# Moving three steps inside the software pipeline of a fused convolution kernel: the activation copy, the two split steps and the residual add

## The chip, the cores and the metric

The kernel runs on one core of a Trainium2 chip. Its engines are TensorE (PE, matrix products; PEld is its weight load), VectorE (DVE), ScalarE (ACT), GpSimd (POOL) and SyncE (SP), which here only issues DMA transfers. Each engine executes its own list of instructions strictly in order; the lists meet only through semaphores. The metric is the device time of one execution in microseconds, lower is better. The profile and its times are of this one core.

## The reference, cut to what matters

The input is `x` of shape 4 x 64 x 256 x 256 in float32. Two layers follow each other, each `x = x + layer(groupnorm(x))`. The change touches only the first of them, which is this (`_gn` is a group norm with 32 groups):

```python
def _L0_conv_ref(x, w_in, w_dw, fft_weight, w_out):      # HID = 170, P = 8
    h = jnp.einsum('oi,bihw->bohw', w_in, x)             # 64 -> 3 * 170 channels
    gate, x_sp, x_fr = jnp.split(h, 3, axis=1)
    sp = conv3x3_depthwise(x_sp, w_dw)
    f = jnp.fft.rfft2(blocks_8x8(x_fr)) * fft_weight
    fr = jnp.fft.irfft2(f)                               # back to the image
    fused = gelu(gate, exact) * (sp + fr)
    return jnp.einsum('oi,bihw->bohw', w_out, fused)

x = x + _L0_conv_ref(_gn(x), ...)
x = x + _L1_conv_ref(_gn(x), ...)                        # state space layer, not touched
```

## The kernel before, in words

For each of the 4 images (batch index `b`) the kernel runs layer 0 (`l0_pe`, `l0_act`, `l0_dve`, `l0_pool`, `l0_sp`, one function for each engine) and then layer 1 in four phases (`pa_*`, `pb_*`). Between them all engines meet. The change lies in `l0_act` and `l0_dve`.

Layer 0 works through an image in 64 tiles `t`; two tiles (left and right half) make a strip of 8 image rows `st = t // 2`. All buffers of a tile exist twice and alternate with `t % 2`. The order of work is written out by hand: each engine has one loop over `t`, whose body mixes steps of the tiles `t - 1`, `t`, `t + 1` and `t + 2`. What one tile passes through is:

- SP loads the raw strip into `raw` (L710).
- `p1` (ACT, L1067) writes `P[0]`, the leading part of the normalised tile in the reduced float format fp32r; `p2` (DVE, L1075) writes `P[1]`, the remainder. So a product with the pair has nearly full precision.
- SP copies both to `H`, shifted by one image row, with two DMAs from on-chip memory to on-chip memory (`load_h_rows`, L704). It waits for `p2`.
- `blocks` (ACT, L975, two instructions) gathers the tile into `xb` in blocks of 8 x 8. It waits for `p2` too.
- The spectral branch in four chunks `c`: `xs` (PE, L776, needs `xb`), `xf` (ACT, L933, PSUM to SBUF), `fs` (PE, L785, forward transform), `z` (DVE, L1085, times the weights). All four chunks of it pass through one PSUM bank, `ps[6]`, so `xs` of a chunk waits for `z` of the chunk before. Then `finv` and `finv42` (PE, L845, L856) transform back.
- The spatial branch for 128 of the 170 channels: `conv` on PE (L815 and L809, from `P`, `H` and `xb`). For the other 42, `pointwise` (PE, L829, from `H`; this is where PE waits for the DMA), `uc` (ACT, L961), and nine taps on DVE (`depthwise`, L1104 for the first, L1107 for the rest).
- The gates: `gate` and `gate42` (PE, L791, L836), `ge` and `ge42` (ACT, L939, L945). `fu`, `fu42` (DVE, L1093, L1113, L1116) join the branches; `fh42` (ACT, L953) and `fl42` (DVE, L1124) split the result of the 42 channels.
- `wout` (PE, L869, L872) is the output product, `x1` (DVE, L1139) adds the residual and writes `xo`, `bn` (DVE, L1151) takes the statistics of that for the next group norm. `gn1_dve` (DVE, L646) takes those of the next image. POOL rearranges `xo` (L1026), SP stores it.

SP's list for a strip is: wait for `x1` of its second tile, load a later raw strip (L710), store `xo` (L745), copy `H` of the next even tile (L704), wait for POOL, store the rearranged `xo` (L752, four DMAs), copy `H` of the next odd tile (L704), and in every second strip load a piece of the next image (L640). All of it is in one queue.

PE's list is not touched. In one pass of its loop it goes: `gate(t)`, `conv(t, 0)`, `finv(t, 0)`, `xs(t+1, 0)`, `conv(t, 1)` around `fs(t+1, 0)`, `xs(t+1, 1)`, `finv(t, 1)`, `gate42(t)`, `fs(t+1, 1)`, `pointwise(t+1)` 0 and 1, `xs(t+1, 2)`, `wout(t-1)`, `fs(t+1, 2)`, `pointwise(t+1, 2)`, part of `conv(t+1, 0)`, `xs(t+1, 3)`, `finv42(t)`, the next part of `conv(t+1, 0)`, `fs(t+1, 3)`.

Of the kernel before, what the change touches and what calls it, by code (L numbers as in the profile page):

```python
# [110 lines left out]
def build(nc, a, NB):  # L111
# [573 lines left out]
    def raw_here(e, b, st):  # L685
        e.wait_ge(sem[f"raw{st % 3}"], 32 * (RAWS[st % 3] * b + st // 3 + 1))
# [4 lines left out]
    def stv_there(e, b, st):  # L691
        e.wait_ge(sem[f"stv{st % 2}"], 64 * (16 * b + st // 2 + 1))
# [232 lines left out]
    def l0_act(e, b):  # L925
        def xf(t, c):
            if t >= NT:
                return
            n = 4 * t + c
            e.wait_ge(sem["xs"], 4 * NT * b + n + 1)  # L930
            if n >= 2:
                e.wait_ge(sem["fs"], 4 * NT * b + n - 1)
            e.activation(XF[n % 2][:], ps[6][:, 0:2 * HID], ACT.Copy).then_inc(sem["xf"], 1)  # L933

        def ge(t, i):
            e.wait_ge(sem["gate"], 2 * (NT * b + t) + i + 1)
            if t >= 2:
                e.wait_ge(sem["fu"], 2 * (NT * b + t - 2) + i + 1)
            e.activation(G[t % 2][:, i, :], ps[i][:], ACT.Gelu).then_inc(sem["ge"], 1)  # L939

        def ge42(t):
            e.wait_ge(sem["gate42"], NT * b + t + 1)
            if t >= 2:
                e.wait_ge(sem["fu42"], NT * b + t - 1)
            e.activation(G42[t % 2][:], ps[5][0:106, :], ACT.Gelu).then_inc(sem["ge42"], 1)  # L945

        def fh42(t):
            if t < 0:
                return
            e.wait_ge(sem["fu42"], NT * b + t + 1)  # L950
            if t >= 2:
                e.wait_ge(sem["wout"], NT * b + t - 1)
            e.activation(FP42[t % 2][0][:], F42[t % 2][:], ACT.Copy).then_inc(sem["fh42"], 1)  # L953

        def uc(t, k):
            if t >= NT:
                return
            e.wait_ge(sem["um"], 3 * (NT * b + t) + k + 1)
            if t >= 2 and k == 0:
                e.wait_ge(sem["tap"], 9 * (NT * b + t - 1))  # L960
            e.activation(U[t % 2][:, 3 * k:3 * k + 3, :].rearrange("c r w -> c (r w)"), ps[(0, 1, 5)[k]][0:106, 0:390],  # L961
                         ACT.Copy).then_inc(sem["uc"], 1)

        def blocks(t):
            if t >= NT:
                return
            e.wait_ge(sem["p1"], NT * b + t + 1)
            e.wait_ge(sem["p2"], NT * b + t + 1)
            if t >= 2:
                e.wait_ge(sem["fi"], 2 * (NT * b + t - 2) + 2)  # L970
            for p in range(2):
                hf = slice(64 * p, 64 * p + 64)
                dst = xb[t % 2][hf, :].rearrange("c (k r w) -> c r k w", k=8, r=8)
                src = P[t % 2][p][hf, 1:9, 1 - p:129 - p].rearrange("c r (k w) -> c r k w", w=16).bitcast(F32)
                ins = e.activation(dst, src, ACT.Copy)  # L975
            ins.then_inc(sem["xb"], 1)

        if not b:
            wp1(e, b)
            p1(e, b, 0)  # L980
        blocks(0)
        p1(e, b, 1)
        xf(0, 0)
        for k in range(3):
            uc(0, k)
        blocks(1)
        for c in range(1, 4):
            xf(0, c)
        for t in range(NT):
            ge(t, 0)  # L990
            ge(t, 1)
            xf(t + 1, 0)
            fh42(t - 1)
            xf(t + 1, 1)
            ge42(t)
            uc(t + 1, 0)
            uc(t + 1, 1)
            xf(t + 1, 2)
            p1(e, b, t + 2)
            uc(t + 1, 2)  # L1000
            xf(t + 1, 3)
            blocks(t + 2)
        fh42(NT - 1)

        e.wait_ge(sem["x1"], NT * (b + 1))
        stv_there(e, b, 29)
        for pw_ in range(2):
            dst, src = to_columns(31, 0, pw_)
            ins = e.activation(dst, src, ACT.Copy)
        ins.then_inc(sem["x1va"], 1)  # L1010
# [43 lines left out]
    def p1(e, b, t):  # L1054
        if t >= NT:
            return
        st, dt = divmod(t, 2)
        if dt == 0:
            raw_here(e, b, st)
        if t == 0:  # L1060
            e.wait_ge(sem["pad"], b + 1)
        if t == 62:
            e.wait_ge(sem["pad31"], b + 1)
        if t >= 2:
            e.wait_ge(sem["gate42"], NT * b + t - 1)
            h_there(e, b, t - 2)
        e.activation(P[t % 2][0][:], raw[st % 3][:, :, 128 * dt:128 * dt + 130], ACT.Identity, bias=nm).then_inc(sem["p1"], 1)  # L1067

    def l0_dve(e, own, b):
        def p2(t):  # L1070
            if t >= NT:
                return
            st, dt = divmod(t, 2)
            e.wait_ge(sem["p1"], NT * b + t + 1)
            e.scalar_tensor_tensor(P[t % 2][1][:], raw[st % 3][:, :, 128 * dt:128 * dt + 130], nm,  # L1075
                                   P[t % 2][0][:].bitcast(F32), ALU.add, ALU.subtract).then_inc(sem["p2"], 1)
# [18 lines left out]
        def depthwise(t, taps):  # L1095
            if t >= NT:
                return
            o = F42[t % 2][:].rearrange("c (a w) -> c a w", a=4)
            for i in taps:
                y, x = divmod(i, 3)  # L1100
                u = U[t % 2][:, y:y + 7:2, x:x + 128]
                if i == 0:
                    e.wait_ge(sem["uc"], 3 * (NT * b + t) + 3)
                    ins = e.tensor_scalar(o, u, wd[0:106, 0:1], None, ALU.mult)  # L1104
                else:
                    e.wait_ge(sem["tap"], 9 * (NT * b + t) + i)
                    ins = e.scalar_tensor_tensor(o, u, wd[0:106, i:i + 1], o, ALU.mult, ALU.add)  # L1107
                ins.then_inc(sem["tap"], 1)

        def fu42(t):  # L1110
            e.wait_ge(sem["fi42"], NT * b + t + 1)
            e.wait_ge(sem["tap"], 9 * (NT * b + t + 1))
            e.tensor_tensor(F42[t % 2][:], ps[4][0:106, :], F42[t % 2][:], ALU.add).then_inc(sem["ad"], 1)  # L1113
            e.wait_ge(sem["ad"], NT * b + t + 1)
            e.wait_ge(sem["ge42"], NT * b + t + 1)
            e.tensor_tensor(F42[t % 2][:], F42[t % 2][:], G42[t % 2][:], ALU.mult).then_inc(sem["fu42"], 1)  # L1116
# [10 lines left out]
        def x1(t):  # L1127
            if t < 0:
                return
            st, dt = divmod(t, 2)  # L1130
            e.wait_ge(sem["wout"], NT * b + t + 1)
            if st >= 2 and dt == 0:
                sth_there(e, b, st - 2)
                e.wait_ge(sem["x1v"], 32 * b + st - 1)
            for p in range(2):
                o = x1h[st % 2].rearrange("c p (a q) w -> c q p a w", q=2)[:, p, :, :, 64 * dt:64 * dt + 64]
                u = ps[7][64 * p:64 * p + 64, :].rearrange("c (a w p) -> c p a w", a=4, p=2)
                r = raw[st % 3][0:64, 1 + p:8 + p:2, 128 * dt + 1:128 * dt + 129].rearrange("c r (w p) -> c p r w", p=2)
                ins = e.tensor_tensor(o, u, r, ALU.add)  # L1139
            ins.then_inc(sem["x1"], 1)  # L1140

        def bn(t):
            st, dt = divmod(t, 2)
            if not dt:
                st -= 1
            if st < 0:
                return
            e.wait_ge(sem["x1"], NT * b + 2 * st + 2)
            v = x1h[st % 2][:].rearrange("c p r w -> c (p r w)")
            for j in (0, 1) if dt else (2, 3):  # L1150
                ins = e.bn_stats(st2[:, 4 * st + j, :], v[:, 512 * j:512 * j + 512])  # L1151
            if t == NT:
                ins.then_inc(sem["bn2"], 1)
# [8 lines left out]
        for t in range(NT):  # L1162
            fu(t, 0)
            z(t + 1, 0)
            depthwise(t, range(4, 7))
            fu(t, 1)
            z(t + 1, 1)
            fl42(t - 1)
            depthwise(t, range(7, 9))
            z(t + 1, 2)  # L1170
            x1(t - 1)
            if t == 60:
                e.tensor_copy(raw[1][:, 9, :], ga[:, 8:9].to_broadcast([128, 258])).then_inc(sem["pad31"], 1)
                e.wait_ge(sem["pad31"], b + 1)
            p2(t + 2)
            z(t + 1, 3)
            fu42(t)
            if b + 1 < NB:
                gn1_dve(e, b + 1, t)
            bn(t - 1)  # L1180
            depthwise(t + 1, range(4))
        fl42(NT - 1)
        x1(NT - 1)
# [841 lines left out]
```

## Time and profile before

| | us |
|---|---|
| median of 3 runs | 11141.72 |
| lowest and highest | 11135.95, 11159.19 |
| the profiled execution, its own time | 11135.95 |
| its span in the trace | 11134.1 |

| engine | busy us | share |
|---|---|---|
| PE | 10016.2 | 90% |
| PEld | 7513.4 | 67% |
| DVE | 8638.1 | 78% |
| ACT | 5473.9 | 49% |
| POOL | 2645.1 | 24% |

The shares are means over stages that have different limits: layer 0 takes up four stretches of the span, one for each image, and layer 1 the rest. TensorE's mean granted clock is 0.962 of full speed. The page's chain of work that ended last says little here: in layer 0 it runs through POOL's rearrangement, which is short and waits nearly all the time. So layer 0 is read from the timeline of single passes of its loop, from the waits and from the granted clock of single passes.

### The profile page before, as it was taken

What the parts mean: (1) busy time and instruction counts of PE and PEld (TensorE: products, weight loads), DVE (VectorE), ACT (ScalarE), POOL (GpSimd) and SP (SyncE); (2) the same over time, 40 slices, a digit from 0 to 9 for tenths busy, and PEclk for the clock granted to TensorE, in tenths of its full rate; (3) what the DMA queues carried; (4) which work ended last, traced back from release to release, by engine and by line L of the source; (5) the groups of instructions that cost most, each with busy time, mean ns of one, the idle gap of its engine ahead of it and who ended that gap; (6) DMA issues with size and microseconds to landing.
All of it is one profiled execution on the core that took longest, in us unless ns stands there. A gap on an engine that the chain in (4) does not pass through costs nothing.

```text
span 11134.1 us, 160803 instructions
## 1 busy us (share of the span) xinstructions
PE 10016.2 (90%) x59942; PEld 7513.4 (67%) x59942; DVE 8638.1 (78%) x12871; ACT 5473.9 (49%) x8567; POOL 2645.1 (24%) x2324
## 2 busy tenths in 40 slices
PE   1899988999899998999989999899998999989998
PEld 1677765767677776675767777667676777757666
DVE  6677778878677777897867777788885777788787
ACT  0444434556644444454754444455474444445557
POOL 0111112233311111333321111222331111122333
PEclk8999999999999999999989999999998999999999
DMA  4566655455556665446556656544565555553555
GB/s 122 121 126 128 127 114 202 159 220 147 148 122 128 123 130 141 179 170 220 149 134 128 133 121 127 170 159 184 184 170 117 119 111 117 112 205 151 198 164 150
DMA packets 1276980, 1650.35 MB, mean 148 GB/s; under 512 B 837532, under 2 KB 1070380, under 8 KB 1174444
## 3 DMA queue, kind: packets, MB, share of 16 engines
q1 hardware_dynamic: 1276204, 1640.07, 55.2%
q8 instruction: 479, 7.85, 0.3%
q14 instruction: 297, 2.43, 0.1%
HBM read 786.71 MB, written 515.00 MB: 117 GB/s over the span
## 4 chain that ended last, share of the span: by engine, by line
issue 40%; PE 37%; DVE 10%; POOL 9%; DMA 2%; ACT 2%; SPq 0%; POOLq 0%; ACTq 0%; DVEq 0%
PE ps L1687 12%; POOL xo L1026 8%; PE ps L1700 6%; PE ps L1278 4%; PE ps L1714 3%; PE ps L1305 3%; DVE S L1476 3%; PE ps L1271 2%; PE ps L1709 2%; PE ps L1342 2%; DVE fp L1445 2%; DVE rs L1265 1%; DVE fx L1436 1%; DMA out<-oh 1%; ACT fp L1399 1%
## 5 line engine op out<-in xcount | busy, mean ns | idle before, releaser
L1026 POOL TENSOR_SCALAR xo<-xo 64x512 f32<-64x512 f32 x504 | 909.3, 1825 | 4606.9 <-DVE xo L1139 4606.9
L1107 DVE SCALAR_TENSOR_TENSOR F<-U,LW,F 106x512 f32<-106x512 f32 x2048 | 1541.4, 753 | 54.4
L1085 DVE TENSOR_TENSOR Z<-ps,LW 128x340 f32<-128x340 f32 x1024 | 521.5, 509 | 1323.2 <-PE ps L785 1323.1
L1687 PE MATMUL ps<-fp,Dwr 128*128 128x512 f32 x6144 | 1471.5, 389 | 0.0
L1687 PEld LDWEIGHTS ps<-fp,Dwr 128*128 128x128 f32 x6144 | 1153.3, 188 | 239.5
L933 ACT ACTIVATE XF<-ps 128x340 f32<-128x340 f32 x1024 | 464.8, 454 | 1436.3 <-PE ps L776 1436.1
L829 PE MATMUL ps<-H,WP 128*106 128x390 f32 x2304 | 656.4, 416 | 398.0 <-DMA H<-P 398.0
L815 PE MATMUL ps<-H,WP 128*128 128x512 f32 x3072 | 919.8, 421 | 0.0
L1278 PEld LDWEIGHTS ps<-RS,Bc 128*128 128x128 f32 x4096 | 574.6, 197 | 483.6 <-DVE RS L1267 240.1
L815 PE MATMUL ps<-P,WP 128*128 128x512 f32 x3072 | 900.8, 415 | 0.0
L1278 PE MATMUL ps<-RS,Bc 128*128 128x128 f32 x4096 | 767.1, 312 | 142.9 <-DVE RS L1267 142.8
L1700 PE MATMUL ps<-XP,Cwr 128*128 128x512 f32 x3072 | 830.4, 407 | 71.5 <-DVE XP L1819 71.5
L961 ACT ACTIVATE U<-ps 106x390 f32<-106x390 f32 x768 | 381.6, 497 | 1014.0 <-PE ps L829 1005.9
L1342 PE MATMUL ps<-fp,Bwr 128*128 128x512 f32 x3072 | 835.5, 409 | 19.1 <-DVE fp L1445 19.1
L1653 POOL TENSOR_TENSOR ah<-tW,ah 128x256 f32<-128x256 f32 x512 | 590.5, 1180 | 1090.3 <-DVE xp L1836 1070.0
L829 PEld LDWEIGHTS ps<-H,WP 128*106 128x106 f32 x2304 | 419.9, 187 | 560.5 <-DMA H<-P 463.7
L785 PE MATMUL ps<-XF,Rfwd 128*128 128x340 f32 x2048 | 781.6, 463 | 9.3 <-ACT XF L933 9.3
L1771 ACT ACTIVATE x<-ps,cst 128x512 f32<-128x512 f32 x512 | 351.1, 686 | 876.2 <-PE ps L1700 848.1
L1643 POOL TENSOR_TENSOR av<-tW,av 128x512 f32<-128x512 f32 x256 | 475.6, 1864 | 1193.9 <-DVE xp L1836 1181.8
L776 PEld LDWEIGHTS ps<-WP,xb 128*128 128x128 f32 x4096 | 618.6, 198 | 156.2 <-issue 92.7
L776 PE MATMUL ps<-WP,xb 128*128 128x170 f32 x4096 | 634.7, 279 | 98.7 <-ACT xb L975 92.2
L815 PEld LDWEIGHTS ps<-H,WP 128*128 128x128 f32 x3072 | 580.0, 189 | 177.3 <-issue 1.4
(295 smaller groups left out, 20758.0 us busy)
## 6 DMA issues: line engine op xcount, KB each, us to landing
H<-P SPq DMA_DIRECT2D x512, 585.0 KB, 8.0
raw<-x SPq DMA_DIRECT2D x240, 640.0 KB, 8.3
fx_d<-fx SPq DMA_DIRECT2D x112, 1024.0 KB, 3.9
fl_d<-fp SPq DMA_DIRECT2D x112, 1024.0 KB, 5.4
fp<-fl_d SPq DMA_DIRECT2D x112, 1024.0 KB, 5.3
fx<-fx_d SPq DMA_DIRECT2D x112, 1024.0 KB, 5.5
x1h_d<-xo SPq DMA_DIRECT2D x256, 256.0 KB, 8.2
x1v_d<-xo SPq DMA_DIRECT2D x512, 128.0 KB, 7.7
```

The lines of the kernel that those rows point to most:

```text
L776: ins = e.matmul(ps[6][:, HID * j:HID * j + HID], xb[t % 2][:, k:k + 128], w(p, W_FR, HID), start=(p == 0), stop=(p == 1))
L785: e.matmul(ps[6][:, 0:2 * HID], Rfwd[:], XF[n % 2][:], start=True, stop=True).then_inc(sem["fs"], 1)
L815: e.matmul(ps[2 + i][:], w(pw_, W_CONV + 128 * j, 128), m, start=(j == 0 and pw_ == 0 and px == 0), stop=False)
L829: ins = e.matmul(ps[(0, 1, 5)[k]][0:106, 0:390], w(pw_, W_U, 106), HH[t % 2][:, px, 390 * k:390 * k + 390], start=(pw_ == 0 and px == 0), ...
L1026: ins = e.tensor_scalar(dst, src, 1.0, None, ALU.mult)
L1085: e.tensor_tensor(Z[t % 2][:, 2 * c:2 * c + 2, :].rearrange("p a b -> p (a b)"), ps[6][:, 0:2 * HID], Wt, ALU.mult).then_inc(sem["z"], 1)
L1107: ins = e.scalar_tensor_tensor(o, u, wd[0:106, i:i + 1], o, ALU.mult, ALU.add)
L1278: ins = e.matmul(o[:, 128 * q:128 * q + 128], Bc[:, c:c + 128], RS[:, m % 2, :], start=True, stop=True)
L1342: ins = e.matmul(o[:], Bwr[:, w, 128 * (2 * s + j):128 * (2 * s + j) + 128], fp[g % 2][x][:, s, :], start=(s == 0 and w == 0 and x == 0), ...
L1653: ins = e.tensor_tensor(o, t, o, ALU.add)
L1687: ins = e.matmul(bank(m)[:], Dwr[:, w, c:c + 128], fq[n % 2][x][:, s2, :], start=(s2 == 0 and w == 0 and x == 0), stop=False)
L1700: ins = e.matmul(bank(m)[:], Cwr[:, w, c:c + 128], XP[x][:, j, :], start=False, stop=(j == 1 and w == 1))
```

## The change

Only the order of steps in two loop bodies changes. No instruction is added or removed, apart from where a step stands, and no buffer, wait or size changes. `blocks` keeps its number of calls: the copy of tile `t + 2` at the end of pass `t` becomes a copy of tile `t + 1` in pass `t`.

```diff
 (l0_act)
         for t in range(NT):
             ge(t, 0)
             ge(t, 1)
+            if t:
+                blocks(t + 1)
             xf(t + 1, 0)
             fh42(t - 1)
             xf(t + 1, 1)
...
             uc(t + 1, 0)
             uc(t + 1, 1)
             xf(t + 1, 2)
-            p1(e, b, t + 2)
             uc(t + 1, 2)
             xf(t + 1, 3)
-            blocks(t + 2)
+            p1(e, b, t + 2)
 (l0_dve)
             fu(t, 1)
             z(t + 1, 1)
             fl42(t - 1)
-            depthwise(t, range(7, 9))
+            x1(t - 1)
+            depthwise(t, range(7, 8))
             z(t + 1, 2)
-            x1(t - 1)
+            depthwise(t, range(8, 9))
...
-            p2(t + 2)
+            bn(t - 1)
             z(t + 1, 3)
-            fu42(t)
             if b + 1 < NB:
                 gn1_dve(e, b + 1, t)
-            bn(t - 1)
+            fu42(t)
+            p2(t + 2)
             depthwise(t + 1, range(4))
```

On VectorE, the stretch that follows `fl42`, up to the first tap of the next tile, stands so before. `F<-U,LW,F` are taps, `Z` is `z`, `xo` is `x1`, `P` is `p2`, `F<-ps,F` and `F<-F,G` are `fu42`, `st1b` is the next image's statistics and `st` is `bn`:

```order
L1107 SCALAR_TENSOR_TENSOR F_134<-U_120,LW,F_134 106x512 [waits s_tap] x2
L1085 TENSOR_TENSOR Z_125<-ps,LW 128x340 [waits s_fs]
L1139 TENSOR_TENSOR xo_141<-ps,raw_113 64x8x64 [waits s_x1v,s_sth0,s_wout]
L1139 TENSOR_TENSOR xo_141<-ps,raw_113 64x8x64
L1075 SCALAR_TENSOR_TENSOR P_116<-raw_114,ga,P_116 128x1300 [waits s_p1]
L1085 TENSOR_TENSOR Z_125<-ps,LW 128x340 [waits s_fs]
L1113 TENSOR_TENSOR F_134<-ps,F_134 106x512 [waits s_tap,s_fi42]
L1116 TENSOR_TENSOR F_134<-F_134,G_130 106x512 [waits s_ge42,s_ad]
L646 BN_STATS st1b<-ginb_144 128x6
L1151 BN_STATS st_143<-xo_142 64x6 [waits s_x1]
```

And this is the same stretch now:

```order
L1140 TENSOR_TENSOR xo_141<-ps,raw_113 64x8x64 [waits s_wout]
L1140 TENSOR_TENSOR xo_141<-ps,raw_113 64x8x64
L1108 SCALAR_TENSOR_TENSOR F_133<-U_119,LW,F_133 106x512 [waits s_tap]
L1086 TENSOR_TENSOR Z_126<-ps,LW 128x340 [waits s_fs]
L1108 SCALAR_TENSOR_TENSOR F_133<-U_119,LW,F_133 106x512 [waits s_tap]
L1152 BN_STATS st_143<-xo_141 64x6 [waits s_x1]
L1152 BN_STATS st_143<-xo_141 64x6
L1086 TENSOR_TENSOR Z_126<-ps,LW 128x340 [waits s_fs]
L646 BN_STATS st1b<-ginb_144 128x6
L1114 TENSOR_TENSOR F_133<-ps,F_133 106x512 [waits s_tap,s_fi42]
L1117 TENSOR_TENSOR F_133<-F_133,G_129 106x512 [waits s_ge42,s_ad]
L1076 SCALAR_TENSOR_TENSOR P_115<-raw_112,ga,P_115 128x1300 [waits s_p1]
```

The residual add comes before both last taps, the taps stand on both sides of `z` of chunk 2, `bn` has moved ahead of `z` of chunk 3, and `p2` has moved from before that `z` to behind `fu42`, the last place ahead of the next tile's taps.

On ScalarE, the stretch from the two `uc` of a tile (U) to the gates of the next pass stands so before; `XF` is `xf`, `P` is `p1`, `xb` is `blocks`, `G_127` are the two `ge` and `FQ` is `fh42`:

```order
L961 ACTIVATE U_119<-ps 106x390 [waits s_tap,s_um]
L961 ACTIVATE U_119<-ps 106x390 [waits s_um]
L933 ACTIVATE XF_123<-ps 128x340 [waits s_fs,s_xs]
L1067 ACTIVATE P_116<-raw_112,ga 128x1300 [waits s_h1,s_gate42]
L961 ACTIVATE U_119<-ps 106x390 [waits s_um]
L933 ACTIVATE XF_124<-ps 128x340 [waits s_fs,s_xs]
L975 ACTIVATE xb_122<-P_116 64x8x8x16 [waits s_fi,s_p2,s_p1]
L975 ACTIVATE xb_122<-P_116 64x8x8x16
L939 ACTIVATE G_127<-ps 128x512 [waits s_fu,s_gate] x2
L933 ACTIVATE XF_123<-ps 128x340 [waits s_fs,s_xs]
```

And now:

```order
L961 ACTIVATE U_119<-ps 106x390 [waits s_tap,s_um]
L961 ACTIVATE U_119<-ps 106x390 [waits s_um]
L933 ACTIVATE XF_123<-ps 128x340 [waits s_fs,s_xs]
L961 ACTIVATE U_119<-ps 106x390 [waits s_um]
L933 ACTIVATE XF_124<-ps 128x340 [waits s_fs,s_xs]
L1068 ACTIVATE P_116<-raw_112,ga 128x1300 [waits s_h1,s_gate42]
L939 ACTIVATE G_127<-ps 128x512 [waits s_fu,s_gate] x2
L975 ACTIVATE xb_122<-P_116 64x8x8x16 [waits s_fi,s_p2,s_p1]
L975 ACTIVATE xb_122<-P_116 64x8x8x16
L933 ACTIVATE XF_123<-ps 128x340 [waits s_fs,s_xs]
```

`p1` has moved behind the third `uc` and the fourth `xf`, and the two instructions of `blocks` have moved from ahead of the two gates to behind them, that is into the next pass of the loop. Their waits are the same.

## Rows read from the trace of the kernel before

**Rows 1.** The page's first line, and two rows of the waits over the span.

```profile
span 11134.1 us, 160803 instructions
...
PE ps L829 <- DMA H<-P: 398.0, 120, 13.6
...
ACT xb L975 <- DVE P L1075: 308.3, 244, 2.3
```

**Rows 2.** `p2` in layer 0 of the first and of the last image.

```profile
L1075 DVE SCALAR_TENSOR_TENSOR P<-raw,ga,P x61: 1556/1558/1735, 345.4 to 1606.1; 128x1300 fp32r<-128x1300 f32 x61
...
L1075 DVE SCALAR_TENSOR_TENSOR P<-raw,ga,P x62: 1556/1557/1735, 8473.9 to 9740.4; 128x1300 fp32r<-128x1300 f32 x62
```

**Rows 3.** Three passes: stretch, its length, busy (instructions) of PE, PEld, DVE, ACT, POOL, clock, DMA, GB/s.

```profile
929.51:948.33 18.82, 18.82 (x129) 14.84 (x127) 15.80 (x25) 8.92 (x15) 0.00 (x0) 1.00 0.56 121
948.33:970.20 21.87, 19.09 (x129) 14.78 (x128) 16.02 (x25) 8.93 (x15) 7.12 (x4) 1.00 0.79 163
1329.50:1355.10 25.60, 22.00 (x129) 16.45 (x131) 16.07 (x25) 9.06 (x15) 7.12 (x4) 0.87 0.69 140
```

**Rows 4.** Timeline of PE: start, duration, what; in brackets the idle time before it.

```profile
923.53 1.31 PE L829 MATMUL ps<-H,WP 128*106 128x390 f32 x6 [2.91 <-DMA H<-P]
...
928.83 0.57 PE L776 MATMUL ps<-WP,xb 128*128 128x170 f32 x4
...
931.19 0.73 PE L785 MATMUL ps<-XF,Rfwd 128*128 128x340 f32 x2
...
935.37 0.66 PE L776 MATMUL ps<-WP,xb 128*128 128x170 f32 x4
...
942.15 1.50 PE L829 MATMUL ps<-H,WP 128*106 128x390 f32 x6
...
944.72 1.08 PE L872 MATMUL ps<-F,LW 128*64 128x512 f32 x4
```

**Rows 5.** Timeline of DVE, same columns.

```profile
929.51 1.56 DVE L1075 SCALAR_TENSOR_TENSOR P<-raw,ga,P 128x1300 fp32r<-128x1300 f32 x1
931.96 0.51 DVE L1085 TENSOR_TENSOR Z<-ps,LW 128x340 f32<-128x340 f32 x1 [0.89 <-PE ps L785]
932.39 0.68 DVE L1113 TENSOR_TENSOR F<-ps,F 106x512 f32<-106x512 f32 x1
...
933.71 0.68 DVE L646 BATCH_NORM_STATS2 st1b<-ginb 128x6 f32<-128x512 f32 x1
...
943.64 1.53 DVE L1107 SCALAR_TENSOR_TENSOR F<-U,LW,F 106x512 f32<-106x512 f32 x2
946.60 0.51 DVE L1085 TENSOR_TENSOR Z<-ps,LW 128x340 f32<-128x340 f32 x1 [1.43 <-PE ps L785]
947.03 1.38 DVE L1139 TENSOR_TENSOR xo<-ps,raw 64x512 f32<-64x512 f32 x2
948.33 1.56 DVE L1075 SCALAR_TENSOR_TENSOR P<-raw,ga,P 128x1300 fp32r<-128x1300 f32 x1
```

**Rows 6.** Timeline of ACT, same columns.

```profile
931.15 2.13 ACT L975 ACTIVATE xb<-P 64x1024 fp32r<-64x1024 f32 x2 [1.26 <-DVE P L1075]
933.30 1.09 ACT L939 ACTIVATE G<-ps 128x512 f32<-128x512 f32 x2
```

**Rows 7.** Timeline of SP's DMA issues, same columns.

```profile
907.64 1.31 SPq L710 DMA_DIRECT2D raw<-x  x2
908.99 1.75 SPq L745 DMA_DIRECT2D x1h_d<-xo  x2
910.83 2.62 SPq L704 DMA_DIRECT2D H<-P  x2
...
931.10 1.26 SPq L704 DMA_DIRECT2D H<-P  x2
```

**Rows 8.** Landing of the two `H` copies issued at 910.83, then of those at 931.10.

```profile
DMA to landing us min/median/max: 10.1/10.9/11.6
...
DMA to landing us min/median/max: 5.0/6.4/7.7
```

## The prediction

> **What bounds the kernel now.** I read the views in this order: the waits, the spacing of one instruction over a whole layer, single passes with their granted clock, and then the timelines of two neighbouring passes. The execution took 11135.95 us, 1.85 us more than its span [rows 1]; it lies 5.8 us under the median of the runs, 11141.72, and I carry every difference over to that median.
>
> The waits show one thing that TensorE, the busiest engine, waits for in this layer: the copies of `H`, 120 times, 398.0 us in all, 3.3 us each [rows 1]. There are 256 passes, so this is about every second one. Next comes the spacing. `p2` is issued once in a pass: 61 loads, so 60 spacings, in the first image give (1606.1 - 345.4) / 60 = 21.0 us a pass, and 61 spacings in the last give 20.8 us [rows 2]. The second and third image give 21.1 and 20.9 by the same view.
>
> Single passes then show where these 21 us are from. A pass without a wait takes 18.82 us, and in it PE is busy for all of 18.82 us: it is bound by TensorE. The next takes 21.87 us with PE busy for 19.09. A third kind takes 25.60 us, with a granted clock of 0.87 where the other two have 1.00, and PE is busy 22.00 us for the same 129 instructions [rows 3]. So a clean pair takes 40.7 us and a mean pair 42.0: some 1.3 us of a pair goes to stretches at the lower of the two clock levels, 1.2 instead of 2.4 GHz.
>
> The long pass is long because `H` lands late. After `x1` of the strip's second tile, SP issues the raw load, the stores of `xo` and only then the copies of `H`, at 910.83, and `pointwise` starts at 923.53 after a wait of 2.91 us [rows 4, 7]. Their landing, 11.6 and 10.1 us from the ends of the two issues [rows 8], fits that start. In the other kind of pass nothing is in front: `p2` ends at 931.07, the copies are issued at 931.10 to 932.36, the later one lands 7.7 us after that [rows 5, 7, 8], at about 940.1, and `pointwise` starts on time at 942.15 [rows 4]. An undisturbed copy thus takes 9.0 us from the end of `p2` to its landing.
>
> **The change part by part.** I count from the start of `pointwise` of tile t+1 on PE (942.15 in the sample [rows 4]) and follow what leads to the same point one pass later. The question is when `p2` of tile t+2 ends, because both `H` and `xb` hang on it. Before, that is 948.33 + 1.56 = 949.89 [rows 5], 7.74 us after my zero.
>
> *The residual add ahead of the taps.* `x1` needs `wout`, whose last product ends at 944.72 + 1.08 = 945.80 [rows 4], so at 3.65. VectorE used to do two taps in that time, from 943.64 on [rows 5]. Now it stands still and starts `x1` at 3.7. That takes 1.30 us until the next instruction (947.03 to 948.33 [rows 5]), then one tap, half of 1.53, then `z` of chunk 2, 0.51: it ends at 6.3. Before, it ended at 946.60 + 0.51, that is at 4.96. The next `xs` on PE must wait for it, because the chunks share a PSUM bank.
>
> *From there to `z` of chunk 3* PE's list is unchanged: `xs` at 928.83, `z` at 931.96, 3.13 us [rows 4, 5]. For the semaphore between I add 0.1 us (ACT started 0.08 us after `p2` ended [rows 5, 6]), so `z` of chunk 3 starts at 9.5. The second tap and `bn` fit in the gap in front of it, and cost nothing while that gap is there; if it were gone, they would cost their 2.0 us.
>
> *`p2` behind all this.* After that `z` (0.43 to the next start) come the next image's statistics (0.6; none in the last image), `fu42` (932.39 to 933.71, 1.32) and `p2` itself, 1.56 [rows 5]. So `p2` ends at 9.5 + 0.43 + 0.6 + 1.32 + 1.56 = 13.4 instead of 7.7. Each of its two followers now closes a loop of one pass:
>
> - `blocks` starts at 13.5, takes 2.13 us [rows 6] and ends at 15.6; `xs(t+2, 0)` can start at 15.7. PE would be there earlier: `fs` of chunk 3 starts 0.77 us before its `z` (931.19 and 931.96), and 4.18 us later comes that `xs` (935.37) [rows 4, 5], which is 9.5 - 0.77 + 4.18 = 12.9. So PE waits 2.8 us. From `xs` to `pointwise` it works without a gap, 935.37 to 942.15, 6.78 us [rows 4]. The loop is 15.7 + 6.8 = 22.5 us.
> - `H` lands at 13.4 + 9.0 = 22.4. That is as long, so the two hide each other: undoing one alone would gain little. For even tiles the queue ahead of `H` may bind instead: it began at 907.64, right behind `x1`, and `pointwise` started 15.9 us later [rows 4, 7]. `x1` now ends at 5.1, so the queue alone would permit 21.0. It does not bind.
>
> A Trainium skill page weighs on the second loop. "DMA: Bandwidth & Descriptors", section on the anatomy of a DMA, gives a fitted time of about 2.0 us plus the bytes over 436 GB/s, on the software path; the two copies of 585 KB would by that estimate take 4.7 us, `H` would land at 18.1, and only the `xb` loop would be left, with the same 22.5. The landings above contradict it for this copy, and the measurement decides.
>
> *The copy for `xb` behind the gates.* Even with `p2` early, this costs something. The two gates take 1.09 us on ACT and the copy 2.13 [rows 6], one behind the other between the first gate product and `xs(t+1, 0)`, 931.19 + 0.73 and 935.37 at the latest [rows 4]; that is 3.2 us in a gap of at most 3.45, and with the products themselves in it PE is 0 to 0.5 us late. In the loop above it is contained, since ACT is free at 13.5. *`p1` later on ACT* costs nothing: it ends near 9 and `p2` starts at 11.8; if `p2` were put early again, it would be late by about 1 us.
>
> *Clock.* The sample shows 1.3 us for a pair, with one PE wait of about 3 us in it. The new schedule has a wait of 2.8 us at `xs(t+2, 0)` in each pass and one of 0.6 us at `xs` of chunk 3. The lower bound for the cost is 0, the upper one is the slow pass's extra 25.60 - 21.87 = 3.7 us [rows 3] halved, 1.9 us a pass. I take 0.4 us, a little under half of the mean pair's 1.3, because about 9 of the 22.5 us are now spent on VectorE, ScalarE and semaphores, beside which slow products are partly hidden.
>
> *Sum.* First three images: 22.5 + 0.4 = 22.9 us a pass against 21.0, +1.9 x 186 passes = 353. Last image, without the statistics: 22.3 against 20.8, +1.5 x 62 = 93. Together +446 us; on 11141.7 that is 11,590 us, 4% slower. Starts and ends of the images are left as they are, and no other stage is touched.
>
> "TensorE: Matmul & The Clock Gate" of the Trainium skill, on the oscillation of the gate, says that a kernel which makes TensorE pause in every round of its loop can pay the return to the low clock in every round. By it the clock cost would be at the upper bound; the third rival below is that case, with its numbers from rows.
>
> **The rivals.**
>
> *A. Only the short waits count.* If `p2` ended by 11 us, say because VectorE makes up time that I have booked as waiting, no loop of one pass would close. A short pass would be 18.8 + 1.3 (the late `z` of chunk 2) = 20.1, a long one 22.0 by the DMA queue, 21.4 us a pass with the clock, +0.4 x 186 + 0.6 x 62 = 112: 11,250 us. For it: VectorE is busy only 15.80 of 18.82 us [rows 3]. Against it: these are not idle times that can be moved, since `x1`, both `z` and `p2` stand one behind the other in one list.
>
> *B. Faster: the queue in front of `H` starts earlier.* `x1` ends 1.2 us earlier after `pointwise` (5.1 against 947.03 + 1.38 - 942.15 = 6.3 [rows 4, 5]), so raw loads and stores drain 1.2 us earlier, and in the passes that wait, `H` lands 1.2 us earlier. 126 such passes give -150 us, 10,990 us. The place is SP's queue at L710 to L704. It decides if `p2` ends by 20.8 - 9.0 = 11.8 in waiting passes and by 18.8 - 9.0 = 9.8 in the others, and my sum puts it at 13.4 in all. For it: the copies are indeed stuck behind two transfers now [rows 7]. Against it: `p2` would have to be 1.5 to 3.5 us earlier than its list permits.
>
> *C. The clock falls in every pass.* The same loop plus 1.9 us: 24.4 and 23.8 us a pass, +3.4 x 186 + 3.0 x 62 = 818: 11,960 us. For it: a pause in each pass. Against it: most of the slow stretches would lie beside VectorE's part.
>
> **How the numbers follow.** A difference of up to 0.2% (22 us) can't be told from none here. My forecast has 0.72, A 0.11, B 0.04, C 0.13 (of which most lies between the sum and its end). The forecast's own range is 11,450 (no clock cost, `p2` 0.3 us earlier) to 11,750 (1 us of clock cost, a copy of `H` that takes half a microsecond longer). The range reaches a little to A and C: 11,330 to 11,790. Slower by over 0.2% has 0.92: forecast, C and nearly all of A, less a little for what I have overlooked in all of them. Faster has 0.05, which is B and a rest; no difference 0.03, the lower end of A.
>
> **What would show it.** In the changed kernel, passes should no longer come in a short and a long kind: `p2` should be spaced evenly, 22.5 us and up. On ACT the copy to `xb` should wait for DVE `P` each time, and PE's `xs` should show idle time released by ACT `xb`, near 2.8 us. `z` of chunk 2 should follow `x1` and one tap, and VectorE should show about 2 us of idle time ahead of `x1`, released by PE L872. PE's wait for the DMA should be short or missing, since `xb` comes 0.1 us later. If PE waits for `H` instead, the copy takes longer than in my sample. If there are still passes of 18.8 us, or if `p2` ends less than 12 us after `pointwise` begins, the sum is wrong and A or B holds; a clock under 0.90 in most passes speaks for C.

## The result and the profile after

The changed kernel takes 11888.16 us (median of 4 runs, 11876.3 to 11892.6), the kernel before 11146.37 us. The ratio is 1.0663, with a 95% interval of 1.0645 to 1.0681: 6.6% slower, 742 us. The forecast was 11,590 us with a range up to 11,790. The direction was right, the loss was 1.7 times as large, and the time lies outside the range.

The page of the changed kernel, its first line, PE's busy time and the granted clock in 40 slices:

```profile
span 11879.3 us, 160803 instructions
...
PE 10363.6 (87%) x59942; PEld 7726.1 (65%) x59942; DVE 8630.6 (73%) x12871; ACT 5468.6 (46%) x8567; POOL 2545.1 (21%) x2324
...
PEclk6999999999999999999999999899998999999999
```

The first line answers to that of [rows 1]: the span is 745 us longer with the same 160803 instructions, and PE is busy 347 us longer (10363.6 against 10016.2) for the same 59942 products. An engine that does the same work in more busy time ran slower; this is the first sign of what the forecast missed. The chain of work is again of no use here, as it goes through POOL.

From the waits over the span (who waited for whom, us, times, longest):

```profile
PE ps L776 <- ACT xb L975: 676.4, 252, 26.7
...
DVE xo L1140 <- PE ps L872: 547.6, 256, 3.7
```

The wait for the DMA, 398.0 us before [rows 1], is not among them any more. In its place TensorE waits 252 times for the copy to `xb`, about 2.4 us each but for the start of the images, and VectorE 256 times, 2.1 us each, for the output product ahead of `x1`.

`p2` in layer 0 of the first and of the last image, which answers to [rows 2]:

```profile
L1076 DVE SCALAR_TENSOR_TENSOR P<-raw,ga,P x62: 1564/1566/1570, 329.5 to 1800.2; 128x1300 fp32r<-128x1300 f32 x62
...
L1076 DVE SCALAR_TENSOR_TENSOR P<-raw,ga,P x64: 1564/1566/1573, 9029.0 to 10486.5; 128x1300 fp32r<-128x1300 f32 x64
```

That is (1800.2 - 329.5) / 61 = 24.1 us a pass in the first image and (10486.5 - 9029.0) / 63 = 23.1 us in the last, against 21.0 and 20.8. The sum (3.1 x 186 + 2.3 x 62 = 719 us) is nearly all of the 745.

One pass as a stretch, and then two pieces of a pass, which answer to [rows 3] (stretch, length, busy of PE, PEld, DVE, ACT, POOL, granted clock, DMA share, GB/s):

```profile
931.90:955.92 24.02, 20.83 (x124) 15.89 (x123) 15.87 (x25) 8.91 (x14) 6.29 (x4) 0.93 0.67 140
960.00:963.40 3.40, 3.38 (x11) 2.76 (x12) 0.85 (x2) 1.08 (x2) 0.00 (x0) 0.60 0.97 197
968.30:980.20 11.90, 11.23 (x79) 8.13 (x78) 7.80 (x14) 5.20 (x9) 0.00 (x0) 1.00 0.04 6
```

There are no short and long passes now; nearly every pass takes 24.0 us. The mean granted clock of a pass is 0.93. It is not spread evenly: in the 3.4 us right behind TensorE's wait it is 0.60, later in the pass 1.00.

The timeline of one pass, the instructions of the forecast's loop only (start, duration, what; in brackets the idle time before it and what ended it), answers to [rows 4 to 7]:

```profile
944.01 1.49 PE L829 MATMUL ps<-H,WP 128*106 128x390 f32 x6
...
946.57 1.08 PE L872 MATMUL ps<-F,LW 128*64 128x512 f32 x4
...
947.70 1.39 DVE L1140 TENSOR_TENSOR xo<-ps,raw 64x512 f32<-64x512 f32 x2 [2.12 <-PE ps L872]
...
949.77 0.51 DVE L1086 TENSOR_TENSOR Z<-ps,LW 128x340 f32<-128x340 f32 x1
...
950.34 0.68 PE L776 MATMUL ps<-WP,xb 128*128 128x170 f32 x4 [0.68 <-DVE Z L1086]
...
953.57 0.51 DVE L1086 TENSOR_TENSOR Z<-ps,LW 128x340 f32<-128x340 f32 x1 [1.44 <-PE ps L785]
...
955.92 1.57 DVE L1076 SCALAR_TENSOR_TENSOR P<-raw,ga,P 128x1300 fp32r<-128x1300 f32 x1
...
957.85 2.12 ACT L975 ACTIVATE xb<-P 64x1024 fp32r<-64x1024 f32 x2 [2.72 <-issue]
...
960.02 0.68 PE L776 MATMUL ps<-WP,xb 128*128 128x170 f32 x4 [2.78 <-ACT xb L975]
...
960.54 2.70 PE L815 MATMUL ps<-P,WP 128*128 128x512 f32 x6
...
963.04 1.35 PE L815 MATMUL ps<-H,WP 128*128 128x512 f32 x3
...
968.34 1.50 PE L829 MATMUL ps<-H,WP 128*106 128x390 f32 x6
```

From the start of `pointwise` at 944.01 the steps are: output product done at 3.64, `x1` at 3.69 after 2.12 us of idle time, `z` of chunk 2 at 5.76, `z` of chunk 3 at 9.56, `p2` ended at 13.48, the copy for `xb` ended at 15.96, `xs` started at 16.01 after a wait of 2.78 us, the next `pointwise` at 24.33. In the usual pass the copy starts 0.1 us after `p2` and the whole takes 24.05; here it started 0.3 us later. Up to `xs`, the forecast had 3.65, 3.7, 5.8, 9.5, 13.4, 15.6 and 15.7. Behind it there is 8.3 us instead of 6.8: six products on `P` take 2.70 us and the next three 1.35. In the kernel before, the same nine take 1.64 and 0.88:

```profile
935.87 1.64 PE L815 MATMUL ps<-P,WP 128*128 128x512 f32 x6
...
937.34 0.88 PE L815 MATMUL ps<-H,WP 128*128 128x512 f32 x3
```

In the other passes that the timeline shows between 900 and 1400 us of the changed kernel, the six take 2.05 to 2.84 us; none takes 1.64.

### The profile page after: what moved, and what is told of

Read it like the earlier page. It is cut to its first block, busy times and chain, and to the rows that moved or that the text cites. A ratio compares the mean times of both kernels' runs of the same rounds, so it can differ in the third digit from the quotient of the medians.

```text
span 11879.3 us, 160803 instructions
## 1 busy us (share of the span) xinstructions
PE 10363.6 (87%) x59942; PEld 7726.1 (65%) x59942; DVE 8630.6 (73%) x12871; ACT 5468.6 (46%) x8567; POOL 2545.1 (21%) x2324
## 4 chain that ended last, share of the span: by engine, by line
issue 45%; PE 35%; DVE 9%; POOL 7%; DMA 2%; ACT 2%; SPq 0%; POOLq 0%; ACTq 0%; DVEq 0%
PE ps L1689 11%; POOL xo L1027 7%; PE ps L1702 6%; PE ps L1280 4%; PE ps L1716 3%; PE ps L1307 3%; DVE S L1478 2%; PE ps L1273 2%; PE ps L1344 2%; PE ps L1711 2%; DVE fp L1447 2%; DVE rs L1267 1%; DVE fx L1438 1%; ACT fp L1401 1%; DMA out<-oh 1%
## 5 line engine op out<-in xcount | busy, mean ns | idle before, releaser
L1027 POOL TENSOR_SCALAR xo<-xo 64x512 f32<-64x512 f32 x504 | 792.4, 1593 | 5465.5 <-DVE xo L1140 5465.5
L776 PE MATMUL ps<-WP,xb 128*128 128x170 f32 x4096 | 687.5, 293 | 848.2 <-ACT xb L975 676.4
L815 PE MATMUL ps<-P,WP 128*128 128x512 f32 x3072 | 1118.6, 498 | 0.0
L815 PE MATMUL ps<-H,WP 128*128 128x512 f32 x3072 | 1017.4, 457 | 0.0
L785 PE MATMUL ps<-XF,Rfwd 128*128 128x340 f32 x2048 | 816.7, 481 | 6.6 <-ACT XF L933 6.6
L975 ACT ACTIVATE xb<-P 64x1024 fp32r<-64x1024 f32 x512 | 540.2, 1055 | 582.0 <-issue 570.5
L815 PEld LDWEIGHTS ps<-H,WP 128*128 128x128 f32 x3072 | 663.3, 216 | 216.5 <-issue 25.7
L815 PEld LDWEIGHTS ps<-P,WP 128*128 128x128 f32 x3072 | 680.3, 237 | 135.8
L1140 DVE TENSOR_TENSOR xo<-ps,raw 64x512 f32<-64x512 f32 x512 | 352.1, 688 | 551.2 <-PE ps L872 547.6
```

The source lines that it names most:

```text
L776: ins = e.matmul(ps[6][:, HID * j:HID * j + HID], xb[t % 2][:, k:k + 128], w(p, W_FR, HID), start=(p == 0), stop=(p == 1))
L785: e.matmul(ps[6][:, 0:2 * HID], Rfwd[:], XF[n % 2][:], start=True, stop=True).then_inc(sem["fs"], 1)
L815: e.matmul(ps[2 + i][:], w(pw_, W_CONV + 128 * j, 128), m, start=(j == 0 and pw_ == 0 and px == 0), stop=False)
L1027: ins = e.tensor_scalar(dst, src, 1.0, None, ALU.mult)
```

## Experiments

All are edits of one of the two kernels; ratios are against the kernel before on the same chip.

**The clock, in the changed kernel.** TensorE is given something to do while it would wait.

```diff
+        def keep_busy(t, n):
+            e.wait_ge(sem["ad"], NT * b + t)
+            for _ in range(n):
+                e.matmul(ps[4][:, 0:128], Rfwd[:], Rinv[:], start=True, stop=True)
...
             finv(t, 0)
+            if t and t + 1 < NT:
+                keep_busy(t, 9)
             xs(t + 1, 0)
```

> The changed kernel, with nine additional 128-column products (about 2.3 us) on TensorE, written to a bank that nobody reads then, in the place where it would wait for the xb copy (2.5 us in the trace of after). Theory 1 (the clock term was mis-sized): the pause in each pass makes the granted clock fall to the lower level right behind it, and this costs 1.5 us a pass; with the pause filled the pass is 22.6 us instead of 24.05, the granted clock in layer 0 is near 1.00, and the time is 11888 - 1.45 x 248 = about 11,530 us. Rival (products behind the copy are slow because of the transfers and copies that run beside them, 0.97 of the DMA engines are busy there): no change of the 24.05 us, or some longer by the filler, 11,890 to 12,000 us.

Measured: 11512.12 us (ratio 1.035, 1.032 to 1.038), 376 us faster than the changed kernel, though it does more work. PE's timeline (same columns) around the place; L878 is the filler:

```profile
941.99 2.17 PE L878 MATMUL ps<-Rinv,Rfwd 128*128 128x128 f32 x18
944.67 0.68 PE L776 MATMUL ps<-WP,xb 128*128 128x170 f32 x4 [0.51 <-ACT xb L982]
945.19 1.65 PE L815 MATMUL ps<-P,WP 128*128 128x512 f32 x6
946.67 0.87 PE L815 MATMUL ps<-H,WP 128*128 128x512 f32 x3
...
951.47 1.49 PE L829 MATMUL ps<-H,WP 128*106 128x390 f32 x6
```

The filler takes 2.17 us of the wait and leaves 0.51. The six products on `P` behind it take 1.65 us and the three on `H` 0.87, their usual times, and from `xs` to `pointwise` (944.67 to 951.47) it is 6.80 us, which is the forecast's 6.78. Transfers and copies beside them are as in the changed kernel, so the rival falls. The comparison holds across the two sets of runs: `h_early`, which is as slow as the changed kernel, took 11893 us beside this one. `p2` in the first image:

```profile
L1083 DVE SCALAR_TENSOR_TENSOR P<-raw,ga,P x62: 1562/1566/1570, 332.0 to 1706.9; 128x1300 fp32r<-128x1300 f32 x62
```

That is (1706.9 - 332.0) / 61 = 22.5 us a pass. The granted clock of 500 us of layer 0, in the kernel before, in the changed one and in this one (columns as above):

```profile
900.00:1400.00 500.00, 461.90 (x2898) 356.77 (x2898) 372.42 (x562) 210.15 (x330) 85.48 (x48) 0.96 0.61 125
```

```profile
900.00:1400.00 500.00, 433.17 (x2549) 332.73 (x2548) 330.30 (x499) 184.98 (x289) 69.24 (x44) 0.92 0.56 113
```

```profile
900.00:1400.00 500.00, 474.07 (x3122) 374.00 (x3121) 351.67 (x532) 197.69 (x310) 69.24 (x44) 1.00 0.59 120
```

0.96, 0.92 and 1.00. The lower clock cost (11888 - 11512) / 248 = 1.5 us a pass, where the forecast had 0.4.

**Opening the loops through `p2`, one and both.** Each of these leaves the remainder out of `xb`, of `H` or of both, so the output differs. In `xb_early` the copy for `xb` takes both halves from `P[0]` and does not wait for `p2`; in `h_early` the copies of `H` take plane 0 twice and wait for `p1`; `both_early` does both.

```diff
 (blocks)
             e.wait_ge(sem["p1"], NT * b + t + 1)
-            e.wait_ge(sem["p2"], NT * b + t + 1)
...
-                src = P[t % 2][p][hf, 1:9, 1 - p:129 - p]...
+                src = P[t % 2][0][hf, 1:9, 1 - p:129 - p]...
 (load_h_rows)
-        e.wait_ge(sem["p2"], NT * b + t + 1)
+        e.wait_ge(sem["p1"], NT * b + t + 1)
...
-                        PP[t % 2][0:64, :, ...]
+                        PP[t % 2][0:64, 0:1, ...].to_broadcast([64, 2, 1170])
```

> The changed kernel, but the copy for xb takes both halves from P[0] and so does not wait for p2 (this leaves out the remainder for the second half, the output differs). This opens the loop over xb and leaves the one over H. Theory 1 (both loops are about equally long, H lands 9.0 us after p2 ends): the pass stays at 13.4 + 9.0 = 22.4 us plus what the clock costs, TensorE waits for H in every pass instead of for xb, 11,500 to 11,900 us. Rival (H is far ahead, only xb binds): the pass falls to about 20.1 us, about 10,950 us.

Measured: 11262.69 us (ratio 1.0126, 1.0097 to 1.0156). Both theories missed. 625 us are gone, far more than the first allowed, yet the pass did not fall to 20.1 us. Its timeline (same columns) from one `pointwise` to the next:

```profile
920.06 1.31 PE L829 MATMUL ps<-H,WP 128*106 128x390 f32 x6 [1.00 <-DMA H<-P]
...
931.78 1.57 DVE L1075 SCALAR_TENSOR_TENSOR P<-raw,ga,P 128x1300 fp32r<-128x1300 f32 x1
...
933.37 3.65 SPq L704 DMA_DIRECT2D H<-P  x2
...
941.58 0.60 PE L829 MATMUL ps<-H,WP 128*106 128x390 f32 x2 [1.32 <-DMA H<-P]
```

TensorE now waits for `H`, 1.32 us, as the first theory had it. But the pass is 941.58 - 920.06 = 21.5 us, not 22.4: `p2` ends at 933.35 and `pointwise` starts 8.2 us later, where the forecast had counted 9.0. The waits over 500 us of it:

```profile
PE ps L829 <- DMA H<-P: 28.3, 23, 1.5
...
PE ps L776 <- DVE Z L1085: 16.0, 24, 0.7
```

And with the pause of 2.5 us replaced by one of 1.2 us, the granted clock of the same 500 us is 1.00:

```profile
900.00:1400.00 500.00, 455.66 (x2887) 343.54 (x2886) 368.21 (x559) 205.35 (x328) 72.23 (x46) 1.00 0.60 122
```

So of the 625 us about 376 are the clock's (`after_fill`), and the other 249, found by subtraction, are 1.0 us a pass, 22.5 less 21.5.

> The changed kernel, but the copies of H take plane 0 twice and wait for p1 instead of p2 (this leaves out the remainder in H, the output differs). This opens the loop over H and leaves the one over xb. Theory 1: no change, 24.0 us a pass, 11,890 us within 0.5%, since in the trace of after TensorE waits for xb alone. Rival (H binds beside xb, as the wait of an earlier kernel for it was 398 us): a gain of 1 us a pass or more, below 11,650 us.

Measured: 11893.05 us (ratio 1.0693), no change from the changed kernel. The loop over `H` is hidden behind the one over `xb`.

> The changed kernel with both edits together: neither the copy for xb nor the copies of H wait for p2 (remainders left out, the output differs). Theory 1 (the two loops through p2 are what makes the pass long, everything else of the change is 1.3 us for the late z of chunk 2 and up to 0.5 us for the copy behind the gates): 20.1 to 20.6 us a pass without the clock's share, 10,850 to 11,100 us. Rival (VectorE's new order by itself makes the pass long, whatever hangs on p2): 22 us or more a pass, above 11,350 us.

Measured: 11041.55 us (ratio 0.9927, 0.9899 to 0.9956). Without either loop the rest of the new order is no loss in total. Passes alternate again, between 20.0 and 21.3 us. So the late `z` of chunk 2 does cost something, as forecast: a short pass takes 20.0 us instead of 18.8, and TensorE stands at that `xs` in it:

```profile
960.93 0.68 PE L776 MATMUL ps<-WP,xb 128*128 128x170 f32 x4 [0.67 <-DVE Z L1085]
```

What makes up for it are the long passes, 21.3 us instead of 21.9 and more, and the clock, 1.00 in the 500 us instead of 0.96.

**ScalarE's and VectorE's part, one at a time.** `dve_only` takes `l0_act` from before, `act_only` takes `l0_dve` from before.

> VectorE's order as in the changed kernel, ScalarE's as before (p1 between the third xf and the third uc, the copy for xb ahead of the gates). Theory 1 (the place of p2 on VectorE makes the loss): p2 ends as late, the copy ends as late, 24 us a pass, 11,890 us within 1%. Rival (the copy behind the gates makes it): near the kernel before, 11,150 to 11,300 us.

Measured: 11888.68 us (ratio 1.0684, 1.0653 to 1.0715), the changed kernel's time to 1 us. All of the loss is in VectorE's list.

> ScalarE's order as in the changed kernel, VectorE's as before. Theory 1: p1 ends at 7.9 + 1.4 us after pointwise, so p2 is late by about 1.5 us and z of chunk 3 behind it by 0.8; short passes of 19.8 us, long ones of 22 to 23, about 11,300 us (1.5% slower than before). Rival (the copy behind the gates makes the loss): 11,700 us or more.

Measured: 11134.87 us (ratio 0.9997, 0.9985 to 1.0009), the same as before. Both theories missed. The wait that the first foresaw is there:

```profile
946.86 1.88 DVE L1076 SCALAR_TENSOR_TENSOR P<-raw,ga,P 128x1300 fp32r<-128x1300 f32 x1 [1.63 <-ACT P L1068]
```

`p2` stands 1.63 us for the late `p1`, and short passes take 19.4 us instead of 18.8, as forecast within 0.4 us. But long passes are 21.9 us, no longer than before. Their end is set by SP's queue, and TensorE, which comes later, waits less there: it waits 27.5 us for `H` in 12 long passes, 2.3 us each, where the kernel before waits 38.1 us in 12, 3.2 us each, and the granted clock of the same 500 us is 0.99 instead of 0.96. That the clock gives back what the short passes lose is the reading of these numbers; no run holds the clock fixed with this order.

**Only `p2` put back.**

```diff
             depthwise(t, range(8, 9))
...
+            p2(t + 2)
             bn(t - 1)
             z(t + 1, 3)
...
             fu42(t)
-            p2(t + 2)
```

> The changed kernel with p2(t + 2) alone put back ahead of bn and of z of chunk 3, where it ends about 10.5 us after pointwise. Theory 1: the xb loop gives 10.5 + 2.3 + 6.8 = 19.6, the H loop 10.5 + 9.0 = 19.5 us, so TensorE with its short waits binds at 20.1 us, and in every second pass the queue in front of H at 21.0; with some of the clock's cost about 20.9 us, 11,100 us, the same as the kernel before or a little faster. Rival (the residual add ahead of the taps makes most of the loss, through z of chunk 2): above 11,500 us.

Measured: 11066.50 us (ratio 0.9946, 0.9923 to 0.9968). This one step makes the whole loss, 822 us; with it undone the rest of the change gains 0.5%. That gain is over a kernel in which the queue in front of `H` binds in every second pass. The short passes take 20.2 us here and 18.8 before, so the rest of the change could be a loss once the queue is put in order (`h_first` below); the two were not run together.

**Half of the copy ahead of `p2`.** This shortens the `xb` loop and leaves no part of the work out:

```diff
             e.wait_ge(sem["p1"], NT * b + t + 1)
-            e.wait_ge(sem["p2"], NT * b + t + 1)
...
             for p in range(2):
+                if p:
+                    e.wait_ge(sem["p2"], NT * b + t + 1)
```

> The changed kernel, but the first of the two instructions of the copy for xb, which reads P[0] alone, waits for p1 only, and the second for p2. It takes 1.06 us out of the xb loop: 13.5 + 0.1 + 1.06 + 0.05 + 6.8 = 21.5 us. The H loop, by xb_early 13.4 + 8.2 = 21.6, then binds. Theory 1 (the loss over the floor is the clock, and it depends on the pause, now about 1.6 us instead of 2.5 to 2.8): 21.7 us a pass if the clock stays up, 23.1 if it still falls in each pass, so 11,300 to 11,650 us. Rival (the loss over the floor does not come from the pause): 24.05 - 1.06 = 23.0 us a pass or more, 11,630 us and up.

Measured: 11295.08 us (ratio 1.0140, 1.0119 to 1.0162), 5 us under the lower end of the first theory's span. The waits and the clock of the 500 us:

```profile
PE ps L776 <- ACT xb L976: 31.9, 23, 1.4
...
PE ps L829 <- DMA H<-P: 5.2, 9, 1.1
```

```profile
900.00:1400.00 500.00, 447.63 (x2827) 339.19 (x2826) 365.25 (x552) 202.66 (x322) 69.33 (x44) 1.00 0.59 119
```

A pause of 1.4 us in each of 23 passes leaves the clock at 1.00, where one of 2.5 us brought 0.92. `p2` in the first image:

```profile
L1077 DVE SCALAR_TENSOR_TENSOR P<-raw,ga,P x53: 1564/1566/1570, 352.9 to 1479.9; 128x1300 fp32r<-128x1300 f32 x53
```

That is (1479.9 - 352.9) / 52 = 21.7 us a pass, as forecast. But it is not the loop over `H` alone that binds: TensorE waits for `xb` in all 23 passes, and for `H` in only 9 of them, 5.2 us in all.

**The queue in front of `H`.** First in the kernel before:

```diff
         for st in range(32):
...
+            load_h_rows(e, b, 2 * st + 4)
             e.wait_ge(sem["x1"], NT * b + 2 * st + 2)
             if st + 3 < 32:
...
-            load_h_rows(e, b, 2 * st + 4)
             e.wait_ge(sem["x1v"], 32 * b + st + 1)
```

> The kernel before, with the copies of H of the even tile issued first in SP's list for a strip, ahead of the raw load and the stores of xo. Theory 1 (in the kernel before every second pass waits because these copies stand behind two transfers in the one queue): they are issued at the end of p2, land 9.0 us later, at 16.8 us after pointwise and before they are needed at 18.8; all passes take 18.82 us, with no pause no lower clock, 11,146 - 126 x (42.0 - 37.7) = about 10,600 us. Rival (it is the bandwidth of the DMA engines, not the order in the queue): the wait stays or moves to the next pass, 11,000 to 11,150 us.

Measured: 10632.41 us (ratio 0.9555, 0.9527 to 0.9583), 4.5% faster. SP's issues of a strip, and the 500 us of layer 0:

```profile
911.94 20.06 SPq L704 DMA_DIRECT2D H<-P  x4
932.12 5.10 SPq L710 DMA_DIRECT2D raw<-x  x2
937.26 2.02 SPq L746 DMA_DIRECT2D x1h_d<-xo  x2
939.33 8.75 SPq L752 DMA_DIRECT2D x1v_d<-xo  x4
```

```profile
900.00:1400.00 500.00, 500.00 (x3258) 394.02 (x3258) 422.50 (x638) 236.53 (x372) 92.67 (x52) 1.00 0.70 142
```

The copies of an even tile are merged in one row with those of the odd tile before, all ahead of the raw load. PE is busy for 500.00 of 500.00 us at a clock of 1.00: all passes are the short ones of [rows 3], 18.8 us. The DMA engines carry more than before (0.70 of their time instead of 0.61), so bandwidth was not what made `H` late; its place in the queue was.

> The changed kernel with the copies of H of the even tile first in SP's list. Theory 1 (in the changed kernel the queue in front of H does not bind, p2 does): no change, within 0.3% of 11,888 us. Rival (the queue still matters, since TensorE's trace can't tell xb from H when both come at nearly one time): 11,650 us or less.

Measured: 11891.24 us (ratio 1.0676), no change. The same edit is worth 504 us where the queue binds and nothing where `p2` does.

**The clock, in the kernel before.** The filler, ten products, ahead of `pointwise` of even tiles.

> The kernel before, with ten additional 128-column products (about 2.6 us) on TensorE ahead of pointwise of every even tile, where it waits 2.9 us for H. Theory 1 (the mean pair's 1.3 us over its clean length are the lower clock that follows this pause): the pairs fall to 40.7 us, 11,137 - 126 x 1.3 = 10,970 us. Rival (the long passes vary for another reason, such as the transfers): no change, 11,120 to 11,160 us.

Measured: 11031.11 us (ratio 0.9903, 0.9883 to 0.9924), 104 us faster, with the clock at 1.00:

```profile
900.00:1400.00 500.00, 491.19 (x3244) 392.09 (x3243) 390.62 (x590) 218.78 (x343) 91.18 (x52) 1.00 0.64 132
```

That lies between the two expectations. The lower clock costs the kernel before about 104 us, 0.8 us a pair on the mean over the images, and not 1.3; by this, about a fifth of the 504 us of `h_first` is the clock's.

**The best version.** `h_first`, and at an image's start the copies of `H` of its first two tiles ahead of the load of the next image:

```diff
+        load_h_rows(e, b, 0)
+        load_h_rows(e, b, 1)
         if b + 1 < NB:
             gn1_sp(e, b + 1, 0)
-        load_h_rows(e, b, 0)
-        load_h_rows(e, b, 1)
```

> The kernel before with the copies of H of even tiles first in SP's list for a strip (as in h_first, 10,632 us), and at the start of each image the copies of the first two tiles ahead of the load of the next image's first piece. Theory 1: 18.82 us a pass as in h_first, and of the wait of 11 to 14 us at the start of three images a few us less each: 10,605 to 10,630 us, 4.5% faster than the kernel before.

Measured: 10620.27 us (4 runs, ratio 0.9533, 0.9517 to 0.9549), 4.7% faster than the kernel before, as expected. How much of that the two copies at the start bring is not resolved: the intervals of `h_first` and of this run overlap.

## Why the prediction was wrong, step by step

- *What bounds the kernel now.* Right in its main part: TensorE, and in every second pass SP's queue in front of `H`; `h_first` shows it. Two numbers were read wrongly. The mean pair's excess over the clean pair was put down to the clock alone, 1.3 us, where `before_fill` shows 0.8. And the landing times [rows 8] were counted from the ends of the issues. Counted from their starts, 931.10 + 0.6 + 7.7 = 939.4, the copy takes 8.3 us from the end of `p2`, and 8.2 was measured in `xb_early`. My reading passed its test on the long pass because there the issues themselves were slow: 910.83 + 0.96 is both the end of the first issue and the start of the second, and 11.6 us after it `pointwise` starts either way.
- *The residual add ahead of the taps, and `p2` behind all this.* Right to 0.1 us at each point of the list: `x1` at 3.7, `p2` ended at 13.5 (13.4).
- *The loop over `xb`.* Right: wait 2.8 us forecast, 2.5 to 2.8 found; floor 22.5 us forecast, and 22.5 us a pass found once the clock was held up (`after_fill`). Its 11512 us is within 22 us of the sum without its clock term, 11,590 less 0.4 x 248 = 11,490. The profile does not name `p2` as what the copy waits for, as the prediction expected (it shows "issue"), but the copy starts 0.1 us behind it, and in `xb_early`, where it does not wait for `p2`, TensorE's wait for `xb` is gone.
- *The loop over `H` as long as that over `xb`, "undoing one alone would gain little".* Wrong by the 0.8 us above, and by the clock: freeing `xb` alone gained 625 us. For `H` alone it was right (`h_early`).
- *Clock.* This is the step that failed the forecast. The term was 0.4 us a pass and is 1.5, 376 us in all. The reason given was that much of a pass is spent on VectorE and ScalarE, beside which slow products are hidden. But the clock does not fall somewhere in the pass; it is at the lower level right behind the wait, and that is the stretch from `xs` to `pointwise` in which TensorE alone makes the loop. All of the slowness there is on the path. The term should have been bounded pass by pass with the wait's place in mind: the nine products right behind it cost (2.70 - 1.64) + (1.35 - 0.88) = 1.5 us in the timeline above, which lies inside my own bounds of 0 and 1.9, near rival C. The upper bound was itself made without a reason: the slow pass's 3.7 us belong to one pass with one wait, and were halved for a kernel with one such wait in each pass.
- *The copy behind the gates and `p1` later.* Right that both are hidden while `p2` is late (`dve_only` takes as long as the changed kernel). With `p2` early they cost 0.6 us in short passes and nothing in total (`act_only`).
- *Rivals.* C, the clock in every pass, 11,960 us, was the case that came, at 1.5 instead of 1.9 us. It had a chance of 0.13, too low, since the long passes of [rows 3] already came with and without a lower clock behind the same kind of wait. The sign given for it was wrong too: 1.5 us lost to the lower clock in 24 leave the mean of a pass at 0.93, and "under 0.90" would have ruled out the case that came. "TensorE: Matmul & The Clock Gate" of the Trainium skill says, on the oscillation of the gate, that a loop in which TensorE waits can pay the return to the low clock in every round. The trace agrees, with 0.60 right behind the wait and 0.93 over the pass; the price was 1.5 us and not the upper bound of 1.9. B did not come, but its mechanism fits what `p2_back` shows: long passes take 20.7 to 22.0 us between 900 and 1400 us, instead of 21.9 to 25.6. How much of the 0.5% gained there is this and how much is the clock, which has shorter waits too, was not separated. The prediction's estimate of 4.7 us for the two copies, from the fit in "DMA: Bandwidth & Descriptors" of the Trainium skill (anatomy of a DMA, software path), stands against 8.2 us measured from the end of `p2` to `pointwise` (`xb_early`); the measurement counts.

Left open: why the copy on ScalarE now and then starts 0.3 us after `p2` instead of 0.1. It costs little and was not tried. Also open is why one wait brings the lower clock and the next does not. These are two neighbouring long passes of the kernel before:

```profile
3700.75 2.26 PE L829 MATMUL ps<-H,WP 128*106 128x390 f32 x6 [2.73 <-DMA H<-P]
...
3743.42 1.31 PE L829 MATMUL ps<-H,WP 128*106 128x390 f32 x6 [3.19 <-DMA H<-P]
```

Behind a wait of 2.73 us the six products take 2.26 us, behind one of 3.19 us they take 1.31, their full speed. In the changed kernel, with 2.5 us in each pass, every pass looked at was slow behind the wait. So the length of the wait alone does not tell.

## What to carry to other kernels

When a step is moved in a software pipeline, count from one use of the moved result to the next use one pass later. If that loop is longer than the busiest engine's pass, it is the new pass time, and idle time elsewhere in the same list can't help. Ask then what follows right behind the new wait: if it is TensorE's own stretch of the loop, the lower clock after the pause can be paid there in full and in every pass, as it was here. A queue that carries urgent and patient transfers is worth ordering by urgency before any engine's list is touched; here one moved line gave 4.5%, and three gave 4.7%.

## What the hardware showed beyond that

Additional work made the kernel faster: nine products a pass, thrown away, gained 376 us, with the granted clock of layer 0's 500 us up from 0.92 to 1.00. Pauses of 1.4 us (`xb_split`) left the granted clock at 1.00 and those of 2.5 us in each pass of the changed kernel brought its mean to 0.92; with pauses of 3.2 us in every second pass it was 0.96. And the DMA engines moved 142 GB/s at 0.70 of their time in `h_first`, 14% more than before, without a wait.
